# A routed expert phase set up inside the last batches of the attention before it

## The diff under test

Both phases become one block with one arena of memory, in which the expert phase's buffers lie on those of the attention that are used up first. SP queues the pieces of w1 in iteration GROUPS - 2 and those of w2 in iteration GROUPS (both in the same queue as the attention's transfers), and later the rows for padding slots. ACT makes the high parts and DVE the low parts, which POOL made before, at set places of the last iterations. The one-hot matmuls make a table of token numbers only, half as wide and in fp32r; the two gates of a token are written behind its normalised row and behind its residual in device memory, whose half rows grow from 512 to 520 numbers, and arrive with the gathered row. The rings of gathered rows and of results become one buffer shorter, and the next gather into a buffer waits for the finished result of the tile before it. The chain of routing and placing operations on DVE keeps its arithmetic. The core of the diff:

```diff
-XG, YO = 6, 4
+XG, YO = 5, 3
+WIDE = D + 8
...
+        rows = nc.dram_tensor("rows_d", (DUMP + YO * P, 2 * WIDE), F32, kind="Internal").ap()
...
+        in_a, end_a = region(start)
+        w1_h, w1_l = in_a("w1_h", [P, E, DC, DE], F32R), in_a("w1_l", [P, E, DC, DE], F32R)
...
+        in_b, end_b = region(zone_b)
+        w2_l, w2_h = in_b("w2_l", [P, E, 2, D], F32R), in_b("w2_h", [P, E, 2, D], F32R)
+        after_w2 = end_b[0]
+        xg = in_b("xg", [P, XG, 2 * WIDE])
+        hid, hTs = in_b("hid", [P, 2, DE]), in_b("hTs", [P, 2, 2, 2, P], F32R)
...
+        hot_row = region(zone_c)[0]("hot_row", [P, TT, P], F32R)
+        in_y, end_y = region(zone_y)
+        y_out, y_raw = in_y("y_out", [P, YO, WIDE]), in_y("y_raw", [P, 2, D])
...
+                def load_pieces(first, last):
+                    for n in range(first, last):
+                        src, _, lo = pieces[n]
+                        sp.dma_start(lo.bitcast(F32), src).then_inc(ew_in[n], 16)
+
                 for g in range(-2, GROUPS + LAST):
                     t, b = g % NG, g // NG
+                    if g == GROUPS:
+                        sp.wait_ge(s_full, 12 * GROUPS)
+                        load_pieces(E, 2 * E)
...
+                    if g == GROUPS - 2:
+                        wait_full(sp, "K1", GROUPS - 1)
+                        load_pieces(0, E)
+                        sp.dma_start(b1_s[:, :], b1).then_inc(eb_in, 16)
                     if 0 <= g + 1 < GROUPS:
                         put_max(g + 1)
+                    if g == GROUPS:
+                        sp.wait_ge(zeroed, 3)
+                        for n in range(YO):
+                            sp.dma_start(rows[DUMP + P * n:DUMP + P * (n + 1), :], zero[:, :]).then_inc(dump_out, 16)
+                        sp.dma_start(by_token[:, :, WIDE + D:2 * WIDE], gate8[0:QP, :, :]).then_inc(pad_out, 16)
+                        sp.wait_ge(b1_hi, 1)
+                        sp.dma_start(b1_hl[0:1, :, :].bitcast(F32), b1_th[:, :].bitcast(F32)).then_inc(b1_both, 16)
+                        sp.wait_ge(b1_lo, 1)
+                        sp.dma_start(b1_hl[1:2, :, :].bitcast(F32), b1_tl[:, :].bitcast(F32)).then_inc(b1_both, 16)
                 sp.wait_ge(x1_out, 16 * B)
                 sp.wait_ge(xn_out, 16 * B)
+                sp.wait_ge(route, 15)
+                sp.dma_start(by_token[:, :, D:WIDE], gate8[0:QP, :, :]).then_inc(gate_out, 16)
+                sp.wait_ge(table_done, 2)
+                sp.dma_start(b2_all[:, :, :], b2.rearrange("(a e) n -> a e n", a=1).broadcast_to([P, E, D])
+                             ).then_inc(b2_in, 16)
+                for n in range(YO):
+                    sp.wait_ge(added[n], 16 * len(range(n, TILES, YO)))
 
             @block.gpsimd
             def _(pool):
...
+                def after(g):
+                    if g != GROUPS:
+                        return
+                    wait_full(pool, "K1", GROUPS - 1)
...
+                    pool.memset(ones_r[:, :].bitcast(F32), 1.0).then_inc(made, 1)
+                    pool.memset(b1_hl[:, :, :].bitcast(F32), 0.0).then_inc(zeroed, 1)
+                    pool.wait_ge(pv_done, 3 * GROUPS)
+                    wait_full(pool, "den", GROUPS - 1)
+                    pool.memset(zero[:, :], 0.0).then_inc(zeroed, 1)
+                    pool.memset(gate8[:, :, :], 0.0).then_inc(zeroed, 1)
...
+                def gather(i):
+                    if i >= XG:
+                        pool.wait_ge(t_full, i - XG + 1)
+                        pool.wait_ge(y_done, i - XG + 1)
+                    pool.indirect_dma_start(out=xg[:, i % XG, 0:WIDE], out_offset=None, in_=halves,
+                                            in_offset=bass.IndirectOffsetOnAxis(ap=column(table_x, i), axis=0)
...
+                def gather_both(i):
+                    pool.wait_ge(y_done, i - XG + 1)
...
+                pool.wait_ge(dump_out, 16 * YO)
+                pool.wait_ge(pad_out, 16)
+                pool.wait_ge(gate_out, 16)
+                pool.wait_ge(x1_out, 16 * B)
+                pool.wait_ge(xn_out, 16 * B)
+                pool.wait_ge(table_done, 1)
+                for i in range(XG):
+                    gather(i)
+                pool.wait_ge(table_done, 2)
+                for i in range(HALF_TILES):
+                    gather(i + XG)
+                    add_rows(i)
+                for n in range(YO):
+                    pool.wait_ge(added[n], 16 * len(range(n, HALF_TILES, YO)))
+                gather_sum(HALF_TILES)
+                for i in range(HALF_TILES, TILES):
+                    if i + 1 < HALF_TILES + XG:
+                        gather_sum(i + 1)
+                    if i + XG < TILES:
+                        gather_both(i + XG)
+                    put_rows(i)
+
...
+                def w_part(n):
+                    src, hi, lo = pieces[n]
+                    act.wait_ge(ew_in[n], 16)
+                    act.activation(hi, lo.bitcast(F32), ACT.Copy).then_inc(ew_hi, 1)
+
+                def after(g):
+                    if g == GROUPS - 2:
+                        for n in range(3):
+                            w_part(n)
+                    if g == GROUPS:
+                        act.wait_ge(b1_full, 1)
+                        act.activation(b1_th[:, :], HP[0:2 * E, 0, 0:P], ACT.Copy).then_inc(b1_hi, 1)
+                        for n in range(3, E):
+                            w_part(n)
+                        act.wait_ge(pv_done, 3 * GROUPS)
+                        act.wait_ge(sum_step, 5 * GROUPS)
+                        act.wait_ge(kst_in[1], 48 * (GROUPS // 2))
+                        act.wait_ge(qst_in[1], 48 * (GROUPS // 2))
+                        for n in range(E, 2 * E):
+                            w_part(n)
...
+                def y_scale(i):
+                    act.wait_ge(y_read, i + 1)
+                    if i >= YO:
+                        act.wait_ge(added[i % YO], 16 * (i // YO))
+                    act.wait_ge(g_in[i % XG], 16 * (i // XG + 1))
+                    act.activation(y_out[:, i % YO, 0:D], y_raw[:, i % 2, :], ACT.Identity,
+                                   scale=xg[:, i % XG, D:D + 1]).then_inc(y_done, 1)
...
+                def w_part(n):
+                    src, hi, lo = pieces[n]
+                    dve.wait_ge(ew_hi, n + 1)
+                    dve.tensor_tensor(out=lo, in0=lo.bitcast(F32), in1=hi, op=ALU.subtract).then_inc(ew_lo, 1)
+
+                def after(g):
+                    if g == GROUPS - 1:
+                        for n in range(3):
+                            w_part(n)
+                    if g == GROUPS:
+                        dve.wait_ge(b1_hi, 1)
+                        dve.tensor_tensor(out=b1_tl[:, :], in0=HP[0:2 * E, 0, 0:P], in1=b1_th[:, :],
+                                          op=ALU.subtract).then_inc(b1_lo, 1)
+                        for n in range(3, 6):
+                            w_part(n)
+                    if g == GROUPS + 2:
+                        dve.wait_ge(made, 9)
+                        dve.tensor_scalar(upper[:, :], iota[:, :], float(DUMP + 1), lane[:, 0:1], ALU.add,
+                                          ALU.is_gt).then_inc(masks, 1)
+                        for n in range(6, 2 * E):
+                            w_part(n)
 
...
+                def find_columns(i):
+                    tiles = iota[0:QP, HALF_TILES * i:HALF_TILES * i + LC]
+                    if i:
+                        dve.wait_ge(hot_used, CHUNKS * i)
+                    dve.tensor_tensor(out=hot_eq[0:QP], in0=tiles.unsqueeze(1).broadcast_to([QP, TT, LC]),
+                                      in1=high[0:QP, i, :].unsqueeze(2).broadcast_to([QP, TT, LC]),
+                                      op=ALU.is_equal).then_inc(col_done, 1)
+                    dve.wait_ge(col_done, 2 * i + 1)
+                    dve.tensor_tensor(out=hot_tok[0:QP], in0=hot_eq[0:QP],
+                                      in1=token[0:QP, :].unsqueeze(2).broadcast_to([QP, TT, LC]),
+                                      op=ALU.mult).then_inc(col_done, 1)
+
+                def find_rows(i, c):
+                    tt = slice(CHUNK * c, CHUNK * (c + 1))
+                    dve.tensor_tensor(out=hot_row[0:QP, tt, :],
+                                      in0=iota[0:QP, :].unsqueeze(1).broadcast_to([QP, CHUNK, P]),
+                                      in1=low[0:QP, i, tt].unsqueeze(2).broadcast_to([QP, CHUNK, P]),
+                                      op=ALU.is_equal).then_inc(row_done, 1)
...
+                dve.wait_ge(xn_out, 16 * B)
+                for i in range(2):
+                    find_columns(i)
+                    for c in range(CHUNKS):
+                        find_rows(i, c)
+                    write_table(i)
+                dve.memset(y_out[:, :, D:WIDE], 0.0)
...
+                dve.wait_ge(which_done, 1)
+                x_low(0)
+                e = expert_of(0)
```

(194 more changed lines are left out.)

606 lines of the change are left out of this document (171 added, 435 removed).

## The program it belongs to

```python
x = x + xattn(layernorm(x), ctx_768, Wq, bq, Wk, bk, Wv, bv, Wo, bo)   # 16 heads of 32, softmax over 750
xn = layernorm(x)
logits = cos(xn, centroids) + xn @ w_route.T                            # 8 experts
gates = softmax(where(logits >= second_largest(logits), logits, -inf))
h = gelu(einsum('bsd,edh->bseh', xn, w1) + b1)                          # 512 -> 256 for each expert
out = x + einsum('bse,bsed->bsd', gates, einsum('bseh,ehd->bsed', h, w2) + b2)
```

## The kernel as it stood

| what | us |
|---|---|
| time before, median of 3 (lowest to highest) | 1739.54 (1738.03 to 1740.2) |
| the profiled execution's own time | 1738.97 |
| its span in the profile | 1737.2 |
| PE busy | 1569.7 (90%) |
| DVE busy | 1065.3 (61%) |
| POOL busy | 1116.3 (64%) |
| ACT busy | 937.7 (54%) |

### Profiler output for the unedited kernel

How to read it: one execution, slowest core, us unless ns; L and a number is a source line. 1 busy time by engine, 2 the same in 40 slices (tenths; PEclk the granted TensorE clock), 3 DMA queues, 4 the chain that set the end, 5 groups by cost and what they waited for, 6 DMA issues and landing times. The chain is left out here.

```text
span 1737.2 us, 33074 instructions
## 1 busy us (share of the span) xinstructions
PE 1569.7 (90%) x11775; PEld 1282.3 (74%) x11775; DVE 1065.3 (61%) x1516; ACT 937.7 (54%) x2048; POOL 1116.3 (64%) x962
## 2 busy tenths in 40 slices
PE   5899999999999999999999999999986148998996
PEld 4677787777777787877877777878754047997775
DVE  6556666666676666666666666676651763544554
ACT  4456666666656666665666666656642303553332
POOL 3366766677776767667777767677665822776543
PEclk9999999999999999999999999999996557999999
DMA  7564767666766657676667666676551714886552
GB/s 193 90 98 79 132 100 131 109 122 105 128 101 121 117 96 132 101 135 102 123 104 128 103 113 119 105 130 100 94 88 43 244 32 103 147 151 164 188 186 101
DMA packets 104605, 206.67 MB, mean 119 GB/s; under 512 B 12815, under 2 KB 41775, under 8 KB 104320
## 3 DMA queue, kind: packets, MB, share of 16 engines
q1 hardware_dynamic: 88672, 160.52, 51.5%
q0 software_dynamic: 15776, 44.05, 10.5%
HBM read 75.23 MB, written 35.13 MB: 64 GB/s over the span
## 5 line engine op out<-in xcount | busy, mean ns | idle before, releaser
L768 DVE TENSOR_REDUCE mx<-X 112x1 f32<-112x752 f32 x512 | 480.7, 939 | 355.1 <-PE X L1019 353.6
L337 POOL TENSOR_TENSOR psum_p<-psum_p,pr 125x896 f32<-125x896 f32 x256 | 540.4, 2111 | 175.8 <-ACT pr L557 152.4
L557 ACT ACTIVATE pr<-S 125x448 f32<-125x448 f32 x768 | 395.0, 544 | 224.6 <-PE S L1042 217.2
L1042 PEld LDWEIGHTS S<-qst,kst 128*125 128x125 f32 x1536 | 234.7, 188 | 110.8 <-issue 49.6
L1042 PE MATMUL S<-qst,kst 128*125 128x224 f32 x1536 | 286.8, 290 | 24.9 <-ACT pr L557 19.6
L1019 PE MATMUL X<-kh_s,q_own 128*112 128x376 f32 x1024 | 272.4, 347 | 8.7 <-DVE mx L768 8.1
L334 POOL TENSOR_TENSOR psum_p<-pr 125x896 f32<-125x896 f32 x64 | 135.7, 2121 | 95.6 <-ACT pr L557 95.6
L1058 PE MATMUL O<-pr,v 125*32 125x224 f32 x3072 | 188.7, 364 | 1.9 <-ACT pr L557 1.9
L1019 PEld LDWEIGHTS X<-kh_s,q_own 128*112 128x112 f32 x1024 | 153.9, 177 | 47.9 <-issue 27.1
L321 POOL TENSOR_TENSOR ctx_l<-ctx_r,ctx_h 128x750 fp32r<-128x750 f32 x48 | 85.4, 1807 | 75.6 <-ACT ctx_h L472 75.6
L217 PE MATMUL M<-ctx_h,wk_h 128*128 128x376 f32 (+1 forms) x384 | 128.9, 336 | 0.0
(11 more groups left out here) (209 smaller groups left out, 3244.2 us busy)
## 6 DMA issues: line engine op xcount, KB each, us to landing
kst<-kh_s SPq DMA_DIRECT2D x128, 375.0 KB, 7.4
kst<-kl_s SPq DMA_DIRECT2D x64, 375.0 KB, 10.7
ctx_r<-ctxT SPq DMA_DIRECT2D x48, 375.0 KB, 12.4
qst<-qh_s SPq DMA_DIRECT2D x128, 112.0 KB, 2.9
rows_d<-x_res SPq DMA_DIRECT2D x32, 448.0 KB, 11.0
xg<-w SPq DMA_DIRECT2D x16, 512.0 KB, 3.8
x_ln<-x SPq DMA_DIRECT2D x16, 448.0 KB, 11.4
x_res<-x SPq DMA_DIRECT2D x16, 448.0 KB, 3.5
```

What stands on the lines that cost most here:

```text
L337: pool.tensor_tensor(out=total, in0=total, in1=tiles[half], op=ALU.add).then_inc(sum_step, 1)
L557: act.activation(pr[0:KP, (3 * g + p) % 2, j, :, :], S[0:KP, n % SB, 0:2 * NQ].rearrange("p (i n) -> p i n", i=2), ACT.Exp).then_inc(exp_d ...
L768: dve.tensor_reduce(mx[0:QP, u:u + 1], X[0:QP, :, 0:HALF[0][1]], AX.XY, ALU.max).then_inc(max_done, 1)
L1042: last = pe.matmul(S[0:KP, n % SB, NQ * h:NQ * (h + 1)], kst[:, i, j, o:o + KP], qst[:, i, j, :], start=True, stop=True)
```

## A guess before measuring

The prediction took the 103 us of mostly serial DVE and PE work between attention and experts as the stretch to shorten. Its terms, 64 - 25 - 3 - 5 = 31 us less, gave 1709 us, range 1680 to 1738.

## Measured

Faster: a run takes 2.6% less time than it did.

The changed kernel took 1693.57 us (median of 4 runs, 1691.94 to 1696.22) against 1739.87 us before: 46 us less, a ratio of 0.9739 with a 95% interval of 0.9724 to 0.9755. The profiled execution took 1696.22 us, with a span of 1694.4 us.

What follows compares the result with a forecast made beforehand.

Steps and rivals of the forecast that it cites:

- Set-up of the expert phase: Between last logits and first expert matmul: about 39 us instead of 103, 64 us less.
- Logits to placed slots: Routing and placing on DVE, free of GpSimd's weight split, fall to undisturbed lengths: 17 us instead of 54.
- Table matmuls: At half the columns and in fp32r, hidden behind DVE's one-hot rows: 19 us for both halves against 40.
- The attention's end: Attention's tail: 25 us later for w2 and padding rows queued ahead, about 3 us more for w1.
- The term for w1: Loading w1 in the attention's last groups costs about 3 us.
- The term that was too dear: 4 MB of w2 queued before the last residual load makes that load leave some 16 us later.
- the store behind the padding rows: Last x1 store, awaited by the normalisation, behind 2.7 MB of rows and 3,584 small packets; 9 us left for it.
- Expert loop: Gathers released by the finished tile, one buffer less in each ring: about 5 us more.
- The strongest way to end slower: Gate transfers cost 36 us each, longer gathers stall PE half a microsecond a tile: about 1750 us; slower overall 0.11.

## Review

### Why the prediction was right

The measured outcome, 46 us less, has one main cause: GpSimd no longer subtracts weights while DVE routes and places the tokens. The stretch from the last logits to the placed slots fell from 54.4 to 16.4 us. Taking GpSimd's subtraction out of the kernel before, with ACT writing plain copies in its place, shortened that stretch to 28.9 us and the time to 1710.4 us (4 us of that from an attention that ended earlier in that execution); putting twelve such subtractions back into the changed kernel beside the same operations made the stretch 38.3 us and the time 1716.0 us, 22.4 us more than without. By these two runs the cause is worth 22 to 25 us. The Trainium skill, page "SBUF — State Buffer", section "Who interferes with whom", says that a DVE instruction with two SBUF inputs contends with a GpSimd instruction that reads SBUF, and that a reduction never does on this chip; the rows agree: with GpSimd busy, operations that take 0.42 us alone took up to 2.65 us, reductions still 0.42 us.

The forecast was 31 us less and 1709 us; the time lies within its range of 1680 to 1738. The mechanism of the gain was right. That the sum came as near as it did is partly luck: against the 42.8 us between the two profiles, it put the set-up's gain 4 us too high, the attention's loss 8 us too high, and the expert loop 8 us too slow. Point by point:

- Set-up of the expert phase, forecast 64 us less: 59.8 us less. "Logits to placed slots at 17 us instead of 54" was right (16.4 instead of 54.4). About 10 of these 38 us are not GpSimd's: before the change the stretch also held a wait of 6 us for the bias transpose and some 3.5 us of masks and zeros, and both now lie in the attention.
- Table matmuls, which should "hide behind DVE's one-hot rows, about 9.5 us a half": mis-sized and wrong in its limit. A half took 11.9 us (from 1383.9 to 1395.8 us), because PE, at a granted clock of 0.50 in this stretch, needs 0.22 us for each of 32 instructions, 7.0 us, against 4.6 us of one-hot rows. PE's gain came from the type: with fp32 operands at the same 36 columns a half took 13.84 us on PE, against 13.90 us at 72 columns before, and the kernel 1706.2 us.
- The attention's end, forecast 25 us later for w2 and the padding rows, and 3 us for w1: 20.0 us for all. That transfers of the attention would stand behind weights in one in-order queue was right; the sizes were off. The term for w1 was too small: its eight pieces took SP 15.80 us to issue and delayed the last scores by 6.7 us (their matmuls start at 1323.30 us instead of 1316.64). The term that was too dear is w2's, 16 us (at the rates named, 289 to 419 GB/s, 4 MB take 10 to 15 us): the last residual load left 21.5 us later, but only 5.0 us of that, beyond w1's, reached the path, since before the change the addition of the residual waited for PE's projection (1332.13 us), not for the load. From that addition to the last logits it took 23.8 us instead of 15.4; these 8.4 us answer to the 9 us that the forecast left for the store behind the padding rows. The rows were 1.6 MB, not 2.7 (the ring of results has three buffers, so three writes of 520 KB). The normalisation did wait for that store, until 1359.82 us, but a hold that the forecast doesn't have ended only 1.2 us before it, at 1358.55 us: GpSimd's scale and shift, slowed by DVE's own ten subtractions. So without the padding rows only about 1.2 us would have been won here (an estimate from these two times); that this term came out right is luck.
- The price of the attention's end could mostly be won back. With three of the eight w1 pieces ahead of the maxima and w2 behind the residual load, the time was 1685.0 us; with DVE's last ten subtractions also held until GpSimd had its layer-norm factors, 1681.1 us (the two intervals overlap). From the last maxima to the last logits it was 48.4 us before the change, 68.4 after it, 60.7 and 53.5 us in these two.
- Expert loop, "the gathers are released by the finished tile, with one buffer less in each ring", forecast 5 us more: 3.0 us less. In the five kernels traced with this loop, from the first expert matmul to the end, it took 280 to 284 us, in the two with the old loop 287 and 288 us. What failed is that the forecast had a price for held gathers only, and put at nothing what the second half of the loop would gain. Up to DVE's bias addition for the 36th tile the loop became 5.4 us longer (137.4 instead of 132.1 us; 135 to 138 us in the five), as much as forecast, though the cause is not shown: PE waited only 1.4 us for a gather there. The rest became 8.4 us shorter (146.4 instead of 154.8 us). The second half no longer sums a tile's result one tile late and gathers the next rows before it stores; which of the two gave the 8.4 us was not tried.
- The strongest way to end slower, 36 us for each transfer of 3,584 gates and PE stalled by half a microsecond a tile, did not occur: such a transfer landed in 5.7 us, the first gather left right after the first table (1396.76 against 1395.84 us), and in all 70 tiles PE waited 3.8 us for gathered rows. DVE's sums waited 9.8 us for theirs, 8.0 of it once, between the two halves (4.0 us in all before the change).

### What to carry to other kernels

When short operations of one engine all take the same odd length, look for a neighbour whose instructions have that length, and move the neighbour's work, not the short operations: off the path it may look free and still set their pace. When loads are brought forward into a running pipeline, place them in the queue behind the transfers that the pipeline's end waits for; "early" in program order puts them ahead of these. And when one hold is removed, look in the trace at which wait ends last next: here it was the same two engines with the roles exchanged, DVE's subtractions holding GpSimd's layer norm.

### What the runs showed of the hardware

- The contention between GpSimd and DVE runs both ways, and not evenly. Beside GpSimd's subtractions (30.90 us for twelve, 2.6 us each) DVE got in between them, one operation or so for each. Not only operations with two inputs are held: before the change a cast of 112 x 16 took 2.27 us, and 0.17 us after it. Beside ten subtractions of DVE, back to back, a GpSimd operation on two columns ended only with the last of them (11.52 us) when both started together, with another order in SP's queue; in the changed kernel, where GpSimd's chain was already running, most of its operations that take 0.2 us alone took about 1.05 us, nearly one DVE subtraction (1.14 us).
- SP's issue is not of fixed price: eight pieces of w1, in rows of 1 KB, with the attention's transfers in flight, took 15.80 us to issue; eight of w2, in rows of 2 KB, 4.09 us. Which of the two differences made it so was not tried.
- 3,584 packets of 32 bytes to device memory landed in 5.7 us on the hardware queue (median of two).
- In fp32, matmuls of 36 columns and of 72 took the same 0.22 us an instruction at a granted clock of 0.50 (13.84 and 13.90 us for 64).
